# Order of a head's projections, and how the attention output is turned for the last pass

## The edit

- A head's projections come in the order kn, qr, the first qn, nk, the other qn, three v, nq, the last v; the table of fills ends at step 36 instead of 38. The first scores of a head wait for the last of kn, qn and qr instead of for nq.
- In the last head, GpSimd issues the loads of the last pass's weights in three parts, each after the last diagonal block of a group of queries, instead of all ahead of the head's masks.
- In the last pass a block of the attention output is loaded as it lies (tokens first) into two buffers instead of four; TensorE turns it, 16 transposes into two PSUM banks, ahead of the fourth matmul group of the step before; ScalarE copies the banks into a buffer of its own. The PSUM banks are those that the transposes of the normed tokens use.

```diff
-NA = 4
+NA = 2
+P_ATT = 29696
...
-    order = kn + qn[:1] + nk + qn[1:] + qr + v[:1] + nq + v[1:]
+    order = kn + qr + qn[:1] + nk + qn[1:] + v[:3] + nq + v[3:]
...
-LAST_FILL = 38
+LAST_FILL = 36
...
+def ready(h):
+    return max(place(h, "qn"), place(h, "kn"), place(h, "qr") if h < NH - 1 else 0) + 1
...
             for i in range(NTC + 3):
                 if i + NA < NTC:
-                    e.wait_ge(S["o_pe"], 4 * (i + 1))
+                    e.wait_ge(S["ta_pe"], 2 * (i + 1))
                     sync_load_at(e, i + NA)
...
         def sync_load_at(e, c):
-            dst = B(P_AT + 2048 * (c % NA), 2048).rearrange("p (f t) -> p f t", t=128)
-            e.dma_start_transpose(dst, attn_spill[128 * c:128 * (c + 1), :]).then_inc(
-                S[f"at_in{c % NA}"], 16)
+            e.dma_start(B(P_AT + 2048 * (c % NA), 2048),
+                        attn_spill[128 * c:128 * (c + 1), :]).then_inc(S[f"at_in{c % NA}"], 16)
...
-                if h == NH - 1:
-                    e.wait_ge(S["pj_pe"], G_BASE[NH])
-                    (the loads of ow 12 to 15, wrt, ua, va)
                 for n, (qg, j, r) in enumerate(STEPS):
...
+                    if h == NH - 1 and j == 4 * qg + 3 and qg < 3:
+                        pool_load_last(e, qg)
+
+        def pool_load_last(e, part):
+            if part == 0:
+                e.wait_ge(S["pj_pe"], G_BASE[NH])
+                e.dma_start(B(P_WR, 512), wrt).then_inc(S["wffn"], 16)
+                for k in range(12, 16):
+                    e.dma_start(B(ow_at(k), 2048), ow[128 * k:128 * (k + 1), :]).then_inc(
+                        S["wow"], 16)
+                return
+            off, src = (P_UA, ua) if part == 1 else (P_VA, va)
+            for k in range(2):
+                e.dma_start(B(off + 4096 * k, 4096), src[:, 4096 * k:4096 * (k + 1)]).then_inc(
+                    S["wffn"], 16)
...
+            pe_at_transposes(e, 0)
             for i in range(NTC + 3):
                 pe_out_step(e, i)
 
+        def pe_at_transposes(e, c):
+            e.wait_ge(S[f"at_in{c % NA}"], 16 * (c // NA + 1))
+            if c >= 2:
+                e.wait_ge(S["t2_ev"], 2 * (c - 1))
+            if c >= 3:
+                e.wait_ge(S["zt_ev"], c - 2)
+            for half in range(2):
+                for k in range(8):
+                    m = e.transpose(PBH(4 + half, 128 * k, 128),
+                                    B(P_AT + 2048 * (c % NA) + 1024 * half + 128 * k, 128),
+                                    B(O_ID, 128))
+                m.then_inc(S["ta_pe"], 1)
+
         def pe_out_step(e, i):
             if i < NTC:
-                e.wait_ge(S[f"at_in{i % NA}"], 16 * (i // NA + 1))
+                e.wait_ge(S["ta_ev"], 2 * (i + 1))
...
             for g in range(4):
+                if g == 3 and i + 1 < NTC:
+                    pe_at_transposes(e, i + 1)
...
-                        m = e.matmul(PB(n % 3), B(P_AT + 2048 * (i % NA) + 128 * k, 128),
+                        m = e.matmul(PB(n % 3), B(P_ATT + 2048 * (i % 2) + 128 * k, 128),
...
                     e.wait_ge(S["h2_rdy"], c + 1)
-                    if c >= 1:
-                        e.wait_ge(S["t2_ev"], 2 * c)
-                    if c >= 2:
-                        e.wait_ge(S["zt_ev"], c - 1)
+                    e.wait_ge(S["ta_ev"], 2 * min(i + 1, NTC))
...
             if n == 0:
-                e.wait_ge(S["pj_ev"], place(h, "nq") + 1)
+                e.wait_ge(S["pj_ev"], ready(h))
...
+            act_at_out(e, 0)
             for i in range(NTC + 2):
                 act_out_step(e, i)
 
+        def act_at_out(e, c):
+            for half in range(2):
+                e.wait_ge(S["ta_pe"], 2 * c + half + 1)
+                if c >= 2:
+                    e.wait_ge(S["o_pe"], 4 * (c - 1))
+                e.activation(B(P_ATT + 2048 * (c % 2) + 1024 * half, 1024), PBH(4 + half),
+                             ACT.Copy).then_inc(S["ta_ev"], 1)
...
                              ACT.Copy).then_inc(S["zt_ev"], 1)
+            if i + 1 < NTC:
+                act_at_out(e, i + 1)
             if i < NTC:
                 e.wait_ge(S["l2_var"], i + 1)
```

More of the change, by code:

```diff
@@ L104 @@
         "at_st1", "at_st2", "o_pe", "x2_ev", "at_in0",
-        "at_in1", "at_in2", "at_in3", "xr_in0", "xr_in1", "xr_in2", "xr_in3",
+        "at_in1", "ta_pe", "ta_ev", "xr_in0", "xr_in1", "xr_in2", "xr_in3",
         "xr_in4", "out_st0", "out_st1", "out_st2", "out_st3", "out_st4",
@@ L361, in sync_program @@
                 e.wait_ge(S[f"at_st{b}"], 16 * len(range(b, 4 * NH, NAT)))
-            for c in range(NA):
-                sync_load_at(e, c)
+            for c in range(NX):
+                if c < NA:
+                    sync_load_at(e, c)
                 sync_load_x(e, c)
-            sync_load_x(e, NA)
             for i in range(NTC + 3):
                 if i + NA < NTC:
-                    e.wait_ge(S["o_pe"], 4 * (i + 1))
+                    e.wait_ge(S["ta_pe"], 2 * (i + 1))
                     sync_load_at(e, i + NA)
```

## What the kernel has to compute

```python
x = x + attn(layernorm(x))
x = x + ffn(layernorm(x))

# attn: 16 heads, 128 plain + 64 rotary columns of q and k, 128 columns of v
q = (rmsnorm(h @ q_a_w) * q_a_ln_w) @ q_b_w            # latent of 1536
kv_raw = h @ kv_a_w                                    # 512 latent, 16 x 64 k_rope
kv = (rmsnorm(kv_raw[..., :512]) * kv_a_ln_w) @ kv_b_w # per head: 128 k_nope, 128 v
k = concat([k_nope, k_rope])
attn = softmax(causal(q @ k.T / sqrt(192))) @ v
return attn.reshape(T, 2048) @ o_w

# ffn: 32 experts of rank 16, top 2
g = softmax(h @ Wr.T) * top2_mask;  g = g / (g.sum() + 1e-8)
out = einsum(g, h @ U, V)
return out * (0.9 + 0.2 * (g @ sigmoid(attr @ Wa)))
```

## The kernel as it stood

| what | before |
|---|---|
| time, median of 3 | 1659.09 us (1653.71 to 1660.78) |
| profiled execution: its time | 1658.0 us |
| its span on the slowest core | 1655.8 us (all cores: 1638.9 to 1655.8) |
| TensorE matmuls busy | 1495.3 us, 90% |
| VectorE busy | 658.4 us, 40% |
| ScalarE busy | 540.0 us, 33% |
| GpSimd busy | 236.8 us, 14% |
| chain that ended last | PE 72%, DVE 9%, DMA 6%, DVEq 5%, issue 4%, ACT 3% |

### One profiled run, no edit

The page is one execution under the profiler, slowest core; times in us unless marked ns, Lnnn a source line. Parts: engine busy times, 40 slices in busy tenths (PEclk is TensorE's granted clock), DMA queues, the critical chain, the costliest instruction groups (busy, mean ns, idle before and its releaser), DMA issues.

```text
span 1655.8 us, 29031 instructions; the slowest of 8 cores (1638.9 to 1655.8 us)
## 1 busy us (share of the span) xinstructions
PE 1495.3 (90%) x10065; PEld 792.4 (48%) x10065; DVE 658.4 (40%) x1241; ACT 540.0 (33%) x931; POOL 236.8 (14%) x404
## 2 busy tenths in 40 slices
PE   4899999999988989989899898999968999999985
PEld 2444444444555555545555455555533444444442
DVE  6661222223433344333443334443412455445542
ACT  3541111100244444545445454555550110111110
POOL 0222443001110111102211122111120000000000
PEclk9999999999999999999999999999988999999996
DMA  9730222354920221111212012110097133334211
GB/s 240 233 52 11 39 38 37 78 105 77 150 39 11 36 42 33 25 28 36 43 33 40 13 36 43 36 30 13 18 167 196 27 127 111 105 104 128 102 52 76
DMA packets 92921, 116.37 MB, mean 70 GB/s; under 512 B 70640, under 2 KB 74864, under 8 KB 86128
## 3 DMA queue, kind: packets, MB, share of 16 engines
q1 hardware_dynamic: 80448, 75.58, 15.0%
q0 software_dynamic: 12336, 38.94, 14.9%
HBM read 115.70 MB, written 29.36 MB: 88 GB/s over the span
## 4 chain that ended last, share of the span: by engine, by line
PE 72%; DVE 9%; DMA 6%; DVEq 5%; issue 4%; ACT 3%; POOL 0%; SPq 0%; ACTq 0%; POOLq 0%
PE PS L503 20%; PE PS L679 14%; PE PS L603 8%; PE PS L701 5%; PE PS L723 5%; PE PS L703 5%; DMA AB<-kr_spill 3%; PE PS L645 3%; PE PS L614 3%; PE PS L673 3%; DMA attn_spill<-AB 2%; PE PS L668 2%; DVEq L966 2%; DVE AB L929 1%; PE PS L685 1%
## 5 line engine op out<-in xcount | busy, mean ns | idle before, releaser
L1093 ACT ACTIVATE AB<-PS,AF 128x512 bf16<-128x512 f32 (+3 forms) x640 | 394.9, 623 | 347.7 <-PE PS L703 328.8
L503 PE MATMUL PS<-AB 128*128 128x512 bf16 x1536 | 336.8, 382 | 5.2 <-ACT AB L988 5.2
L679 PE MATMUL PS<-AB 128*128 128x512 bf16 x1152 | 315.5, 382 | 4.9 <-DVE AB L913 4.5
L701 PE MATMUL PS<-AB 128*128 128x512 bf16 (+3 forms) x640 | 224.1, 350 | 26.3 <-ACT AB L1093 25.5
L603 PE MATMUL PS<-AB 128*128 128x512 bf16 x1024 | 232.9, 382 | 12.9 <-DMA AB<-attn_spill 12.9
L503 PEld LDWEIGHTS PS<-AB 128*128 128x128 bf16 x1536 | 150.7, 98 | 189.0 <-issue 12.5
L723 PE MATMUL PS<-AB 128*128 128x129 bf16 x2176 | 230.9, 221 | 4.5 <-POOL AB L451 4.3
L723 PEld LDWEIGHTS PS<-AB 128*128 128x128 bf16 x2176 | 168.1, 98 | 133.6 <-issue 23.4
L703 PE MATMUL PS<-AB 128*128 128x512 bf16 (+3 forms) x640 | 223.8, 350 | 0.0
L451 POOL TENSOR_TENSOR AB<-AB 128x128 bf16<-128x128 bf16 x256 | 117.8, 467 | 656.7 <-ACT AB L1093 655.5
L679 PEld LDWEIGHTS PS<-AB 128*128 128x128 bf16 x1152 | 111.7, 98 | 131.4 <-issue 11.4
(11 more groups left out here) (100 smaller groups left out, 1040.5 us busy)
## 6 DMA issues: line engine op xcount, KB each, us to landing
AB<-x SPq DMA_DIRECT2D x17, 1024.0 KB, 6.7
AF<-x SPq DMA_DIRECT2D x15, 1024.0 KB, 7.3
AB<-wab POOLq DMA_DIRECT2D x24, 512.0 KB, 7.0
out<-AB SPq DMA_DIRECT2D x9, 1024.0 KB, 4.3
AB<-ow POOLq DMA_DIRECT2D x16, 512.0 KB, 22.1
attn_spill<-AB SPq DMA_DIRECT2D x64, 128.0 KB, 2.0
out<-AF SPq DMA_DIRECT2D x7, 1024.0 KB, 4.4
AB<-qbn POOLq DMA_DIRECT2D x16, 384.0 KB, 6.9
```

Of the source, the lines that this page charges most:

```text
L503: m = e.matmul(PB(2 + u % NU), B(weight_at(n) + 128 * k, 128), B(O_LN1 + 2048 * k + 512 * g, 512), start=(k == 0), stop=(k == 15), skip_gr ...
L679: m = e.matmul(PB(bank), B(w + 128 * k, 128), B(O_QLAT + 2048 * k + 512 * part, 512), start=(k == 0), stop=(k == size - 1), skip_group_che ...
L701: e.matmul(PB(st % 2, o, w), B(A_KN + 2048 * b + 128 * j, 128), B(A_QN + 2048 * b + q0, w), start=True, stop=False, skip_group_check=True)
L1093: e.activation(B(A_P + 512 * (st % NP) + o, w), PB(st % 2, o, w), ACT.Exp, bias=F(F_NB + h % 2, 1), scale=SCALE).then_inc(S["exp_act"], 1)
```

## Measured

The kernel now needs 0.86% less time.

The kernel after takes 1642.74 us against 1655.47 us for the kernel before in the same series (medians of 20 runs each): a ratio of 0.9914, 95% interval 0.9895 to 0.9934. The profiled execution of after has a span of 1643.5 us on its slowest core; before it was 1655.8 us. Each series also has executions in a slower state of the chip, which the ratios and intervals leave out; without them no median here moves by as much as 1 us.

The account below looks back on a forecast made before the run. The prediction took TensorE as the limit in attention and a TensorE-VectorE chain in the last pass. 1659 - 35 - 5 + 14 gave about 1633 us, put at 1637 us, range 1624 to 1653.

Parts of the forecast that it names:

- The sum: Whole kernel: 1659 us less 35 and 5, plus 14, about 1633 us, put at 1637 us.
- Squares, 35 us forecast: Attention heads: TensorE's 38.6 us wait for the squares feeding the sum matmuls nearly all goes, about 35 us saved.
- Some of the squares' wait may return at the head boundary: Between heads: part of the saved wait may come back, so 1637 us was forecast instead of about 1633 us.
- Last head, 5 us forecast: Last head: split GpSimd loads end TensorE's 3.71 us wait behind them and the half clock after it, about 5 us.
- The gap, "should stay about the same": Ahead of the last pass: the 12.9 us wait stays; shorter load, added turning and copying, later weight loads beside the final store.
- The last pass, 14 us forecast: Last pass: new transposes on TensorE's part of the chain, 0.89 us in each of 16 steps, add about 14 us.
- the slow side that I had named: Last pass: copies not hidden, 47 us, and half the squares' wait becomes waits for the bound; about 1681 us, slower 0.08.

## Afterwards

### Why the prediction was right in direction and too large in size

**The main cause.** Moving both rotary query projections ahead of the key sum, and three value groups instead of one ahead of the query sum, gives VectorE time to make the squares (for the sums that bound the scores) behind other matmuls. With that one line changed in the kernel before, it went from 1662.7 to 1616.4 us, and TensorE's 38.6 us of waiting for the squares went to none, while its wait for VectorE at the query projections rose only from 4.5 to 6.4 us. The two moves were not tried apart. With the two edits that go with it in the change (fills ending at step 36, first scores freed earlier) but the old order, the wait stayed at 38.3 us and the kernel got 0.5% slower. The whole change keeps only 12.7 us, since the rest of it costs: the two edits, a longer gap ahead of the last pass, and the transposes in the pass.

**The sum.** Of the 22 us forecast, 1659 to 1637 us, 12.7 us came, 1655.5 to 1642.7 us; the sum began at 1659 us, the median of the first three executions, 3.6 us above that of the series. By the stages of the profiled executions the heads got 35.8 us shorter against 36 forecast (35 and 5, less 4 held back), the gap 10.7 us longer against nothing, the last pass 12.2 us longer against 14. So the gap is the miss. That the heads fit so closely is partly luck: a larger gain than forecast and a loss that was not priced nearly cancel there, as the next steps show.

**Squares, 35 us forecast: right mechanism.** The one line gave 46 us (43 to 50 us by the interval; 41.7 us between the spans of the two profiled executions), more than the wait itself. Part of the excess is the clock: before, four of the twelve stretches from 440 to 1140 us (eleven of 60 us, one of 40 us) had a mean granted clock of 0.97; with the line alone all twelve had 1.00. In each of the four the clock fell once, just after TensorE had waited for the squares (3.55, 3.56, 3.02 and 2.04 us). One such place of before, in windows of 2 us (columns: length; busy us and instructions of PE, PEld, DVE, ACT, POOL; granted clock; DMA share; GB/s):

```profile
706.00:708.00 2.00, 1.62 (x15) 0.94 (x13) 0.10 (x1) 1.19 (x3) 0.81 (x2) 1.00 0.34 105
708.00:710.00 2.00, 0.00 (x0) 0.00 (x0) 2.00 (x2) 0.24 (x1) 1.06 (x2) 1.00 0.00 0
710.00:712.00 2.00, 1.06 (x14) 0.49 (x14) 1.93 (x5) 0.15 (x1) 0.00 (x0) 0.92 0.00 0
712.00:714.00 2.00, 1.80 (x7) 0.90 (x8) 0.55 (x1) 0.22 (x1) 0.42 (x1) 0.50 0.29 66
714.00:716.00 2.00, 2.00 (x9) 0.84 (x8) 0.00 (x0) 0.69 (x1) 0.00 (x0) 0.72 0.00 0
```

TensorE stood still for 3.0 us, waiting for the squares, went on for about 1 us at full clock, and then ran for some 3 us at 0.50 of it, 1.2 GHz instead of 2.4 GHz. A mean of 0.97 over 60 us is 1.8 us of full-speed work lost, about 7 us in four such stretches. The forecast priced the wait and not the clock behind it. Most waits left the clock alone: there were 21 for the squares between 440 and 1140 us.

**"Some of the squares' wait may return at the head boundary," 4 us held back: too little.** The two edits around the order cost about 9 us (1625.7 us with them, 1616.4 us without, in two series). The earlier end leaves the last three steps of each head without filler matmuls instead of the last one, and the gaps ahead of the scores grew from 18.2 to 26.5 us from 440 to 1140 us. Which of the two edits makes the loss was not tried. I had not priced them at all; that the new order would gain more without them was not seen.

**Last head, 5 us forecast: right in itself.** With the loads split, the time from the last but one mask of the 15th of the 16 heads to the last value matmul was 31.4 us instead of 36.8 us, and 36.4 us again in the kernel after with all loads issued at once. But the loads then cost as much in the gap.

**The gap, "should stay about the same": the step that failed.** It grew by 10.7 us, from 13.1 to 23.8 us. I had named the cause (the last loads beside the final store) and given it no price. The final store of the attention output took 14.66 us among the loads; with the loads of va, the last 2 MB of weights, moved behind the first two blocks of the attention output it took 3.17 us, the gap was 12.6 us and the kernel 10.6 us faster. Turning and copying make up 3.2 us of the gap; with the DMA transpose back the gap was still 21.4 us. With all loads issued at once as before, the time was that of the change, 1642.6 us: the 5 us gained at the masks and the 6.5 us lost in the gap cancel, within what the runs can tell. The 13.1 us of before were not free of the loads either: a store of 31.00 us there kept VectorE waiting 4.5 us. The Trainium skill (DMA: Bandwidth & Descriptors, Queues, rings and completion order) says that a DMA engine takes turns between the queues that have work, a packet at a time, so a store shares with whatever is queued beside it; the trace agrees with the sharing, with 14.7 us for a store whose median is 1.9 us, and with GpSimd's queue at 80.4% of the engines. The turns of single packets no run here shows.

**The last pass, 14 us forecast: right.** It grew by 12.2 us, from 407.1 to 419.3 us. Sixteen transposes take 0.90 us on the chain, a step went from 23.4 to 24.3 us, and TensorE's waits for VectorE did not move. ScalarE's copies stayed hidden, so the slow side that I had named did not come about. With the DMA transpose back, the pass was 406.1 us.

**Turning on TensorE instead of in the DMA** did not pay here. The Trainium skill (VectorE: DVE Perf Modes, The three transpose paths) gives TensorE 390 ns and the DMA 1309 ns for one 128x128 block in bf16. In rows of this case TensorE is faster too, and both are quicker than that: 16 blocks in 0.90 us, about 0.06 us each, against 4.72 us for a transposing load of 16 blocks, about 0.3 us each. But TensorE waited for the transposing loads only once, 12.9 us ahead of the first block, and never in the steps behind it, while the new transposes are on the chain in each step.

### What to carry to other kernels

When a small matmul waits for an elementwise result, move whole groups of independent matmuls ahead of it before anything else is changed; the gain can exceed the wait, as TensorE ran at half clock for some 3 us after four of the 21 waits here. Time each part of a bundled change alone: here one line was worth 46 us, and the rest took about 33 of them back (42 and 29 us by the profiled spans). Turning that the DMA did unseen cost nothing, and on the engine that sets the time it cost 12 us; and loads that are not needed yet belong behind the store that the next stage waits for.

### What the runs showed that I had not expected

A store of 128 KB took 1.9 us in the median and as much as 14.7 to 31.6 us beside the weight loads of the same core, so that 2 MB of loads whose first use lies three steps of 24 us later cost 10.6 us of the whole kernel.

Ending the filler work two of forty steps earlier, together with freeing a head's first scores earlier, cost 8 to 9 us over 15 head boundaries, though both look like a relief for the head boundary.
